# Two-layer adaLN block on one Trainium2 core: the modulation is computed inside the layer-0 program, and the zero stores are issued by ScalarE

## The chip, the cores and the metric

The kernel runs on one core of a Trainium2 chip. The metric is the device time of one execution in microseconds (us). The engines are called by their short names: PE (TensorE), DVE (VectorE), ACT (ScalarE), POOL (GpSimd) and SP (SyncE, which here only issues DMAs). PEld is PE's weight load.

## The reference, cut to what matters

```
mod = (silu(L0_c) @ L0_wmod).reshape(6, 256)       # 256 -> 6 x 256, one vector per layer
sa, ca, ga, sb, cb, gb = mod
ga = (2 * (ga >= 0) - 1) * max(|ga|, 0.25)         # gb likewise
h = layernorm(x) * (1 + ca) + sa
x = x + ga * decaying_linear_attention(h)          # sigmoid keys and queries, Wv, Wo
h = layernorm(x) * (1 + cb) + sb
x = x + gb * moe(h)                                # 8 experts, the best two of each token
# layer 1: its own c and wmod, another attention, and a block of softmax attention and four experts
```

x has 4096 tokens of 256 numbers. Everything is float32.

## The kernel before

The program is a row of blocks. All engines meet at the end of each.

1. `setup` (lines 95 to 190) computes the modulation of both layers. SP loads six arrays: the vector c, `wmod` of both layers (3 MB), Wv and Wo of layer 0, Wo and its bias of layer 1. All six count up one semaphore, and ACT waits for all of them before it computes `silu_c`. DVE copies it 128 wide into `silu_rep`. PE multiplies it with `wmod` twice: as rows (line 132, 24 matmuls, the gates and layer 1's `sb1`, `cb1`), and as columns (line 141, 64 matmuls with one column each, the shifts and scales `modc`). It also multiplies Wv with Wo (line 148). DVE then forms the gates (lines 159 to 174), `modc` (177 to 180), the folded `wv0` (184), and scales `wo1` and `bo1` (187, 188).
2. `fronts` (lines 206 to 651) is layer 0 up to the scatter. It works on eight chunks of 512 tokens in a software pipeline of twelve steps. In step a, PE transposes the normalised chunk a (line 349), projects it to keys and queries (380) and to values (398); chunk a-1 goes through scores, state update and output (356, 363, 390, 414, 416); chunk a-2 through its second transpose and the gate logits (407, 432); chunk a-3 through the ranking matmul (440). DVE normalises (503), turns (586, 570), updates the state (614) and x (625), and computes the places of chunk a-4's tokens (`carry_over`, `positions`, line 557 writes `pos`). ACT does the other half of the evacuations (456, 462, 469, 473, 478).
   POOL's queue has, in each step: the eight indirect DMAs that scatter chunk a-4's rows to `xs` (322; the first ones wait for all zero stores), the scaling of one expert's W2 by the gate (327, eight in all, in steps 1 to 8), `rstd_of(0, a+2)` and `rstd_of(1, a-1)` (308, 310: the reciprocal square roots for the two normalisations). SP loads x and the constants, then issues 16 stores of zeros to `xs` (289, 2.1 MB each), and only then stores the scaled W2 of one expert after the other and loads the next but one (292, 295). DVE sets the `zeros` tile with a memset (572) before its first work.
3. `experts_pass` reads `xs` by blocks of 256 rows; then layer 1 follows. The change does not touch any of it.

The order of each queue is written out by hand. Every wait is for a count of a semaphore.

Of the kernel before, what the change touches and what calls it, by code (L numbers as in the profile page):

```python
# [26 lines left out]
P = 128  # L27
T = 4096
D = 256
# [65 lines left out]
def setup(nc, d, s):  # L95

    with ExitStack() as ctx:
        sb = lambda n, sh, dt=F32: ctx.enter_context(nc.sbuf_tensor(n, sh, dt))
        sem = lambda n: ctx.enter_context(nc.semaphore(n))
        psum = [ctx.enter_context(nc.psum_tensor(f"set_ps{i}", [P, 512], F32)) for i in range(8)]  # L100
        wmod = sb("wmod", [P, 2, KH, 6 * D])
        cvec = sb("cvec", [P, 2, KH])
        silu_c = sb("silu_c", [P, 2, KH])
        silu_rep = sb("silu_rep", [P, 2, KH, P])
        wvT = sb("wvT", [P, KH, D])
        wo0 = sb("wo0", [P, KH, D])
        raw = sb("gate_raw", [P, 4, D])
        sign = sb("gate_sign", [P, 4, D])
        size = sb("gate_size", [P, 4, D])
        loaded, silu_done, rep_done, mod_done, cols_done = (sem(x) for x in  # L110
            ("mod_loaded", "silu_done", "rep_done", "mod_done", "cols_done"))
        raw_done, sign_done, gates_done, wv_done, fold_done = (sem(x) for x in
            ("raw_done", "sign_done", "gates_done", "wv_done", "fold_done"))
        with nc.Block() as block:
            @block.sync
            def _(sp):
                for dst, src in ((cvec, d["cvec"]), (wmod, d["wmod"]), (wvT, d["wvT"]), (wo0, d["wo0"]),
                                 (s["wo1"], d["wo1"]), (s["bo1"], d["bo1"])):
                    sp.dma_start(dst[:], src).then_inc(loaded, 16)

            @block.scalar
            def _(act):
                act.wait_ge(loaded, 96)
                nc.scalar.activation(silu_c[:], cvec[:], ACT.Silu).then_inc(silu_done, 1)

            @block.tensor
            def _(pe):
                pe.wait_ge(rep_done, 1)
                for layer in range(2):
                    for n in range(3):  # L130
                        for k in range(KH):
                            last = nc.tensor.matmul(psum[3 * layer + n][:], silu_rep[:, layer, k, :],
                                                    wmod[:, layer, k, n * 512:(n + 1) * 512],
                                                    start=k == 0, stop=k == KH - 1)
                last.then_inc(mod_done, 1)
                for layer in range(2):
                    for i, m in enumerate((0, 1, 3, 4)):
                        for h in range(KH):
                            col = (layer * 4 + i) * KH + h
                            for k in range(KH):  # L140
                                last = nc.tensor.matmul(
                                    psum[6][:, col:col + 1],
                                    wmod[:, layer, k, m * D + h * P:m * D + (h + 1) * P],
                                    silu_c[:, layer, k:k + 1], start=k == 0, stop=k == KH - 1)
                last.then_inc(mod_done, 1)
                for h in range(KH):
                    for k in range(KH):
                        last = nc.tensor.matmul(psum[7][:, h * D:(h + 1) * D], wvT[:, k, h * P:(h + 1) * P],
                                                wo0[:, k, :], start=k == 0, stop=k == KH - 1)
                last.then_inc(wv_done, 1)  # L150

            @block.vector
            def _(v):
                v.wait_ge(silu_done, 1)
                nc.vector.tensor_copy(silu_rep[:].rearrange("p a b c -> p (a b) c"),
                                      merged(silu_c[:]).unsqueeze(2).to_broadcast([P, 2 * KH, P])).then_inc(rep_done, 1)
                v.wait_ge(mod_done, 1)

                nc.vector.tensor_copy(raw[:, 0, :], psum[1][:, 0:D])
                nc.vector.tensor_copy(raw[:, 1, :], psum[2][:, D:2 * D])  # L160
                nc.vector.tensor_copy(raw[:, 2, :], psum[4][:, 0:D])
                nc.vector.tensor_copy(raw[:, 3, :], psum[5][:, D:2 * D])
                nc.vector.tensor_copy(s["sb1"][:], psum[4][:, D:2 * D])
                nc.vector.tensor_scalar(s["cb1"][:], psum[5][:, 0:D], 1.0, None, ALU.add).then_inc(raw_done, 1)
                v.wait_ge(raw_done, 1)

                nc.vector.tensor_scalar(sign[:], raw[:], 0.0, 2.0, ALU.is_ge, ALU.mult)
                nc.vector.tensor_scalar(size[:], raw[:], -1.0, None, ALU.mult).then_inc(sign_done, 1)
                v.wait_ge(sign_done, 1)
                nc.vector.tensor_tensor(size[:], size[:], raw[:], ALU.max).then_inc(sign_done, 1)  # L170
                v.wait_ge(sign_done, 2)
                nc.vector.tensor_scalar(size[:], size[:], 0.25, None, ALU.max).then_inc(sign_done, 1)
                v.wait_ge(sign_done, 3)
                nc.vector.scalar_tensor_tensor(s["gates"][:].rearrange("p a b -> p (a b)"), merged(sign[:]), -1.0,
                                               merged(size[:]), ALU.add, ALU.mult).then_inc(gates_done, 1)
                v.wait_ge(mod_done, 2)
                nc.vector.tensor_copy(s["modc"][:], psum[6][:, 0:16]).then_inc(cols_done, 1)
                v.wait_ge(cols_done, 1)
                for i in (1, 3, 5, 7):
                    nc.vector.tensor_scalar(s["modc"][:, KH * i:KH * i + KH], s["modc"][:, KH * i:KH * i + KH], 1.0, None, ALU.add)  # L180
                v.wait_ge(gates_done, 1)
                v.wait_ge(wv_done, 1)
                for h in range(KH):
                    nc.vector.scalar_tensor_tensor(s["wv0"][:, h, :], psum[7][:, h * D:(h + 1) * D], 1.0 - DECAY,
                                                   s["gates"][:, 0, :], ALU.mult, ALU.mult)
                for k in range(KH):
                    nc.vector.tensor_tensor(s["wo1"][:, k, :], s["wo1"][:, k, :], s["gates"][:, 2, :], ALU.mult)
                nc.vector.tensor_tensor(s["bo1"][:], s["bo1"][:], s["gates"][:, 2, :], ALU.mult)
                nc.vector.tensor_copy(s["gb1"][:], s["gates"][:, 3, :]).then_inc(fold_done, 1)
                v.wait_ge(fold_done, 1)  # L190

# [12 lines left out]
def fronts(nc, d, s):  # L206
# [6 lines left out]
    with ExitStack() as ctx:  # L213
# [11 lines left out]
        zeros = sb("zeros", [P, ZROWS * D])  # L225
        w2 = sb("w2", [P, 2, W2ROW])
        stats, mv, rstd = ([sb(f"{n}{k}", sh) for k in range(2)] for n, sh in
                           (("stats", [P, TILES, 6]), ("mv", [P, TILES, 2]), ("rstd", [P, TILES])))
        xh1 = sb("xh1", [P, TILES, D])
        xh2 = sb("xh2", [P, XR, TILES, D])  # L230
        hT = sb("hT", [P, KH, CH])
        h2T = sb("h2T", [P, KH, CH])
# [5 lines left out]
        state = sb("state", [P, RING, KH * D])  # L238
        log, pr, mask = (sb(n, [P, TILES, E0]) for n in ("log", "pr", "mask"))
# [27 lines left out]
             "pos_ready", "zero_stored", "w2_scaled", "w2_stored", "tab_seq"))  # L267
        x_loaded = [sem(f"x_loaded{c}") for c in range(NC)]
        w2_loaded, scattered = ([sem(f"{n}{i}") for i in range(2)] for n in ("w2_loaded", "scattered"))
        X = s["xres"]  # L270
        small = ((wkq, d["wkq"]), (bkq, d["bkq"]), (s["ident"], d["ident"]), (maskT, d["maskT"]), (dcol, d["dcol"]),
# [3 lines left out]
        with nc.Block() as block:  # L275
            @block.sync
            def _(sp):
                x_dram = d["x"].rearrange("(c t p) n -> p c t n", t=TILES, p=P)
                sp.dma_start(X[:, 0], x_dram[:, 0]).then_inc(x_loaded[0], 16)
                for dst, src in small:  # L280
                    sp.dma_start(dst[:], src).then_inc(loaded, 16)
                for c in range(1, NC):
                    sp.dma_start(X[:, c], x_dram[:, c]).then_inc(x_loaded[c], 16)
# [4 lines left out]
                for i in range(ZDMAS):  # L288
                    sp.dma_start(rows[i], zeros[:]).then_inc(zero_stored, 16)
# [10 lines left out]
            def _(g):  # L300
# [32 lines left out]
                for i in range(2):  # L333
                    g.wait_ge(scattered[i], 16 * TILES * NC)
# [1978 lines left out]
```

## Time and profile before

| | us |
|---|---|
| median of 3 runs | 2633.72 |
| the 3 runs | 2634.74, 2633.72, 2627.93 |
| profiled execution, its own time | 2628.4 |
| its span in the trace | 2626.7 |
| `setup`, from the start to the barrier behind it | 42.1 |
| `fronts`, from there to the first DMA of `experts_pass` | 275.5 |

The page of the profile gives PE 93% of the span, ACT 57%, DVE 34%, POOL 16%. In the page's forty slices (65.7 us each) PE shows 5, 9 and 8 tenths in the first three slices and nine tenths in the slice behind them, then 9, 9, 9, 6 tenths. The time from 317.65 us on belongs to parts that stay as they are. The trace is read below by stretches of the first 320 us.

### The profile page before, as it was taken

What the parts mean: (1) busy time and instruction counts of PE and PEld (TensorE: products, weight loads), DVE (VectorE), ACT (ScalarE), POOL (GpSimd) and SP (SyncE); (2) the same over time, 40 slices, a digit from 0 to 9 for tenths busy, and PEclk for the clock granted to TensorE, in tenths of its full rate; (3) what the DMA queues carried; (4) which work ended last, traced back from release to release, by engine and by line L of the source; (5) the groups of instructions that cost most, each with busy time, mean ns of one, the idle gap of its engine ahead of it and who ended that gap; (6) DMA issues with size and microseconds to landing.
All of it is one profiled execution on the core that took longest, in us unless ns stands there. A gap on an engine that the chain in (4) does not pass through costs nothing.

```text
span 2626.7 us, 36340 instructions
## 1 busy us (share of the span) xinstructions
PE 2439.3 (93%) x13932; PEld 1475.4 (56%) x13932; DVE 904.8 (34%) x2010; ACT 1498.7 (57%) x2160; POOL 411.2 (16%) x442
## 2 busy tenths in 40 slices
PE   5989399996978879999999999999999999999999
PEld 3768288884546653222222222222226888888888
DVE  3656322223748783201311130112123333334332
ACT  0323022221536668999999999999995322322331
POOL 1144500004614431000100010010010000000000
PEclk8999599997989989999999999999999999999999
DMA  5952376662202343211321131011003000000000
GB/s 181 430 204 83 119 252 234 233 234 85 78 23 88 108 144 91 68 33 41 99 59 43 50 94 42 19 34 58 15 5 149 25 25 0 25 25 25 25 9 8
DMA packets 109760, 233.78 MB, mean 89 GB/s; under 512 B 17268, under 2 KB 55412, under 8 KB 106756
## 3 DMA queue, kind: packets, MB, share of 16 engines
q1 hardware_dynamic: 103444, 214.68, 24.4%
q0 software_dynamic: 6144, 16.79, 2.1%
q8 instruction: 111, 1.82, 0.3%
q14 instruction: 61, 0.50, 0.1%
HBM read 133.89 MB, written 97.58 MB: 88 GB/s over the span
## 4 chain that ended last, share of the span: by engine, by line
PE 35%; ACT 24%; issue 7%; DVE 4%; POOL 1%; DVEq 0%; ACTq 0%; POOLq 0%
ACT pq_prob L1851 23%; PE pq_ps L1723 6%; PE pq_ps L1706 5%; PE pq_ps L1707 5%; PE pq_ps L1708 5%; PE pq_ps L1621 4%; PE pq_ps L1603 3%; PE pq_ps L1479 1%; POOL pq_prob L1455 1%; PE pq_ps L1525 1%; PE pq_ps L1681 1%; PE pq_ps L1732 1%; DVE pq_headsq L1979 0%; PE pq_ps L1548 0%; DVE pq_xh L1965 0%
## 5 line engine op out<-in xcount | busy, mean ns | idle before, releaser
L1851 ACT ACTIVATE pq_prob<-pq_ps 128x1024 f32<-128x1024 f32 (+3 forms) x1152 | 986.9, 1126 | 31.3 <-PE pq_ps L1603 25.3
L1621 PE MATMUL pq_ps<-pq_prob,s_vx 128*17 128x512 f32 (+3 forms) x4608 | 568.9, 566 | 11.3 <-POOL pq_prob L1455 9.2
L1603 PEld LDWEIGHTS pq_ps<-pq_qst,pq_kst 50*128 50x128 f32 x2304 | 207.7, 184 | 568.2 <-ACT pq_prob L1851 523.9
L1603 PE MATMUL pq_ps<-pq_qst,pq_kst 50*128 50x512 f32 (+3 forms) x2304 | 491.7, 466 | 17.1 <-ACT pq_prob L1851 13.2
L1455 POOL TENSOR_SCALAR_AFFINE_SELECT pq_prob<-pq_prob 128x512 f32<-128x512 f32 x128 | 86.0, 672 | 889.4 <-ACT pq_prob L1851 889.4
L2017 DVE RECIPROCAL pq_out_n<-pq_den 128x512 f32<-128x512 f32 x32 | 107.3, 3352 | 279.2 <-DMA pq_den<-den 279.2
L2011 DVE COPY pq_o_sb<-pq_ps 128x512 f32<-128x512 f32 x32 | 21.9, 686 | 494.7 <-PE pq_ps L1621 494.4
L1621 PEld LDWEIGHTS pq_ps<-pq_prob,s_vx 128*17 128x17 f32 x4608 | 76.5, 95 | 158.8 <-issue 127.3
L763 ACT ACTIVATE ex_hid<-ex_u,ex_w 128x256 f32<-128x256 f32 x78 | 32.7, 470 | 216.6 <-PE ex_u L724 216.6
L1883 ACT ACTIVATE f_ha<-pq_ps 128x512 f32<-128x512 f32 x96 | 57.4, 598 | 158.3 <-PE pq_ps L1708 158.1
L724 PE MATMUL ex_u<-ex_xT,ex_w 128*128 128x256 f32 x624 | 142.1, 381 | 0.0
L737 PE MATMUL ex_d<-ex_w,ex_hid 128*128 128x256 f32 x624 | 140.9, 379 | 0.0
L2176 DVE SCALAR_TENSOR_TENSOR s_xres<-pq_ps,pq_f_we,s_xres 128x192 f32<-128x192 f32 x128 | 47.3, 412 | 259.4 <-PE pq_ps L1723 259.4
L737 PEld LDWEIGHTS ex_d<-ex_w,ex_hid 128*128 128x128 f32 x624 | 118.6, 190 | 16.1
L724 PEld LDWEIGHTS ex_u<-ex_xT,ex_w 128*128 128x128 f32 x624 | 116.4, 192 | 14.4
L875 POOL DMA_INDIRECT lk_yg<-xs,s_pos x64 | 61.9, 966 | 329.6 <-POOLq L203 311.2
L774 DVE TENSOR_SCALAR ex_hid<-ex_u,ex_w 128x256 f32<-128x256 f32 x78 | 34.1, 479 | 159.6 <-PE ex_u L724 159.6
L1723 PE MATMUL pq_ps<-f_downs,f_hb 128*128 128x192 f32 x512 | 85.8, 326 | 0.0
L1723 PEld LDWEIGHTS pq_ps<-f_downs,f_hb 128*128 128x128 f32 x512 | 83.5, 190 | 0.7
L1883 ACT ACTIVATE f_hc<-pq_ps 128x512 f32<-128x512 f32 x48 | 28.7, 598 | 86.1 <-PE pq_ps L1708 86.0
L1707 PE MATMUL pq_ps<-f_pA,f_wrest 128*128 128x512 f32 x192 | 74.8, 390 | 0.0
L1706 PE MATMUL pq_ps<-f_pA,f_wrest 128*128 128x512 f32 x192 | 74.8, 389 | 0.0
(331 smaller groups left out, 3598.3 us busy)
## 6 DMA issues: line engine op xcount, KB each, us to landing
xs<-l_zeros SPq DMA_DIRECT2D x16, 2176.0 KB, 49.3
ex_w<-w2s SPq DMA_DIRECT2D x39, 640.0 KB, 5.8
ex_w<-in_w SPq DMA_DIRECT2D x39, 514.0 KB, 3.8
ex_xt<-xs SPq DMA_DIRECT2D x39, 256.0 KB, 2.7
xs<-ex_y SPq DMA_DIRECT2D x39, 256.0 KB, 2.5
kT<-pq_turned SPq DMA_DIRECT2D x8, 1024.0 KB, 4.3
qT<-pq_turned SPq DMA_DIRECT2D x8, 1024.0 KB, 4.1
pq_kst<-kT SPq DMA_DIRECT2D x64, 128.0 KB, 2.9
```

What stands on the lines that cost most here:

```text
L724: last = nc.tensor.matmul(ps_u[2 * (n % 2) + j // 2][:, j % 2, :], w1[:, n % WR, k * H0 + j * P:k * H0 + (j + 1) * P], xT[:, n % 2, k, :], ...
L737: last = nc.tensor.matmul(ps_d[n % 2][:, t, :], hid[:, n % 2, k, t * P:(t + 1) * P], w2[:, n % WR, k * D:(k + 1) * D], start=k == 0, stop= ...
L1455: nc.gpsimd.affine_select(out=blk, in_=blk, compare_op=ALU.is_ge, fill=0.0, base=0, pattern=[[0, GH], [1, P]], channel_multiplier=-1).then ...
L1603: last = nc.tensor.matmul(ps[:, 2 * pair_of[m] + a, q0:], kst[g % 2][64 * a:64 * a + 50, pair, kc * CH + j * P:kc * CH + (j + 1) * P], qst ...
L1621: last = nc.tensor.matmul(ps[32 * h:32 * h + VW, 6 + u % 2, q0:], vx[:, kc, j, (g * GH + h) * VW:(g * GH + h + 1) * VW], prob[:, n % RING, ...
L1706: nc.tensor.matmul(up_ps[u % 4], weight(name, 0, k, j), parts[src][:, 0, k, :], start=k == 0, stop=False)
L1707: nc.tensor.matmul(up_ps[u % 4], weight(name, 1, k, j), parts[src][:, 0, k, :], start=False, stop=False)
L1708: last = nc.tensor.matmul(up_ps[u % 4], weight(name, 0, k, j), parts[src][:, 1, k, :], start=False, stop=k == kt - 1)
L1723: last = nc.tensor.matmul(down_ps[p][:, t % 2, :], plain[src][:, k, t * P:(t + 1) * P], downs[:, e, k, :], start=k == 0, stop=k == HT - 1)
L1851: nc.scalar.activation(prob[:, n % RING, 2 * pair:2 * pair + 2, q0:], ps[:, 2 * pair_of[m]:2 * pair_of[m] + 2, q0:], ACT.Exp).then_inc(exp ...
L1883: nc.scalar.activation(plain[dst][:, j, :], up_ps[u % 4], ACT.Silu if fn == "silu" else ACT.Gelu).then_inc(act_read, 1)
L2017: nc.vector.reciprocal(out_n[:], den[:]).then_inc(rec_ready, 1)
```

## The change

`setup` is taken out. Its work for layer 0 goes to the head of `fronts`, its work for layer 1 to the end of it. The new orders are these (cut to the core; waits that say nothing new are left out):

```diff
 SP
+ load cvec; wmod[0] parts sa,ca (0.5 MB); X[0]; ident; wmod[0] parts ga, gb; wvT; wo0
  load the small constants                         (nine, ident is above)
+ load X[1]; wmod[0] parts sb,cb
  load X[2..7]; w2[0], w2[1]
- 16 stores of zeros
+ load wo1, bo1; wait cols_done 2, rows_done 1; load wmod[1] (1.5 MB, into the same tile)
  for each expert: wait w2_scaled, store, wait w2_stored, load the next but one
 POOL
+ memset(zeros); memset(halfneg); memset(state)
  each step:
    scatter chunk q        (first: wait for all zero stores)
-   scale w2[e]
    rstd_of(0, a+2); rstd_of(1, a-1)
+   scale w2[e]
 PE
+ wait silu_done, ab_loaded: columns((0, 1))        # 8 matmuls, sa and ca of layer 0
+ rows_of(2), rows_of(5)                            # 4 matmuls, gates of layer 0
+ 8 matmuls Wv x Wo
  steps; in step 0, between the projections and the values:
+     wait sig_done 4, wv_ready, de_loaded: columns((3, 4))     # 8 matmuls, sb and cb
  after the last step:
+     wait one_loaded: rows_of(2), rows_of(5), rows_of(3, two wide), columns((0, 1))   # layer 1
 ACT
+ wait c_loaded: Silu
+ wait cols_ready 1
  step a: exp; hT;
+     if a < 4: 4 x dma_start(rows[i], zeros)       # the zero stores, 16 in all
+               (in step 0 behind zero_set and x_loaded[1])
      ktok; sigmoids; vt; h2T
 DVE
- memset(zeros)
+ spread_silu(0); keep_columns(1)
  stats_of(0, 0); normalise(0, 0)
+ keep_gates(0); fold wv0; spread_silu(1)
  stats_of(0, 1)
  each step:
    hT; carry_over(q);
+   positions(q)                                    # was behind aT
    normalise(1, c); aT;
-   positions(q)
    ... ; state update;
+   in step 0: keep_columns(2)
    ...
  table
+ keep_gates(1); sb1; cb1; keep_columns(3); scale wo1, bo1; gb1
```

`keep_columns` is a copy from PSUM and an add of 1 on a few columns. `keep_gates` is the chain of lines 159 to 174 on 512 columns:

```
v.wait_ge(rows_done, layer + 1)
nc.vector.tensor_copy(gate_raw[:], bank[3][:]).then_inc(raw_ready, 1)
nc.vector.tensor_scalar(gate_sign[:], gate_raw[:], 0.0, 2.0, ALU.is_ge, ALU.mult)
nc.vector.tensor_scalar(gate_size[:], gate_raw[:], -1.0, None, ALU.mult)
nc.vector.tensor_tensor(gate_size[:], gate_size[:], gate_raw[:], ALU.max)
nc.vector.tensor_scalar(gate_size[:], gate_size[:], 0.25, None, ALU.max)
nc.vector.scalar_tensor_tensor(s["gates"][:, 2 * layer:2 * layer + 2, :], gate_sign[:], -1.0, gate_size[:], ALU.add, ALU.mult)
```

The scatters count on four semaphores in place of two, one for each slot of `xh2`.

## Rows read from the trace of the kernel before

**Rows 1.** Stages: length, busy us of PE, PEld, DVE, ACT, POOL; clock, DMA, GB/s

```profile
54.60:69.40 14.80, 13.23 (x32) 7.00 (x32) 4.57 (x14) 4.30 (x7) 4.28 (x4) 0.82 1.06 406
...
118.14:143.69 25.55, 25.55 (x134) 20.23 (x134) 17.26 (x64) 9.05 (x13) 1.27 (x2) 1.00 1.00 428
143.69:179.19 35.50, 27.56 (x135) 21.41 (x134) 17.88 (x71) 9.05 (x13) 17.51 (x16) 0.90 0.52 180
179.19:204.74 25.55, 25.55 (x135) 20.23 (x134) 18.19 (x71) 9.05 (x13) 13.27 (x13) 1.00 0.36 119
...
277.60:308.00 30.40, 6.59 (x30) 5.95 (x28) 13.78 (x87) 1.01 (x2) 23.38 (x24) 0.50 0.28 99
308.00:320.70 12.70, 0.00 (x1) 0.00 (x1) 0.00 (x0) 0.00 (x0) 0.00 (x0) 0.50 0.15 39
```

**Rows 2.** Timeline of the first block: start us, length us, instruction, idle before it

```profile
1.26 0.42 SPq L119 DMA_DIRECT2D wmod<-in_wmod  x1
...
14.04 0.20 ACT L124 ACTIVATE silu_c<-cvec 128x4 f32<-128x4 f32 x1 [11.96 <-DMA s_bo<-in_bo]
...
27.28 8.71 PE L141 MATMUL set_ps<-silu_c,wmod 128*128 128x1 f32 x64
...
27.48 0.42 DVE L159 COPY gate_raw<-set_ps 128x256 f32<-128x256 f32 x1 [12.77 <-PE set_ps L132]
...
32.91 1.23 DVE L174 SCALAR_TENSOR_TENSOR s_gates<-gate_sign,gate_size 128x1024 f32<-128x1024 f32 x1
...
35.85 3.76 PE L148 MATMUL set_ps<-wo,wvT 128*128 128x256 f32 x8
...
39.72 0.75 DVE L184 SCALAR_TENSOR_TENSOR s_wv<-set_ps,s_gates 128x256 f32<-128x256 f32 x2 [3.11 <-PE set_ps L148]
```

**Rows 3.** Timeline of the second block's beginning, step 0

```profile
42.17 0.39 SPq L279 DMA_DIRECT2D s_xres<-in_x  x1
42.33 0.53 POOL L303 MEMSET l_state<- 128x512 f32 x1
...
46.75 1.34 DVE L485 BATCH_NORM_STATS2 l_stats<-s_xres 128x6 f32<-128x256 f32 x4
...
54.62 5.91 PE L380 MATMUL l_ps<-l_hT,l_wkq 128*128 128x512 f32 x7 [0.99 <-DVE l_hT L586]
...
64.24 3.62 PE L398 MATMUL l_ps<-s_wv,l_hT 128*128 128x256 f32 x16
64.44 0.69 ACT L469 ACTIVATE l_kqT<-l_ps,l_bkq 128x512 f32<-128x512 f32 x1 [1.03 <-PE l_ps L380]
```

**Rows 4.** Waits in the second block: engine, line, releaser, us in total, times, longest

```profile
POOL l_w L327 <- DMA l_w<-in_w: 37.5, 2, 33.8
...
DVE l_xh L503 <- POOL l_rstd L310: 16.6, 5, 13.8
```

**Rows 5.** Timeline of steps 2 and 3: scaling and normalisation, together and apart

```profile
96.16 2.90 POOL L327 TENSOR_TENSOR l_w<-l_w,s_gates 128x1280 f32<-128x1280 f32 x1
96.23 3.96 DVE L503 TENSOR_SCALAR l_xh<-s_xres,l_mv,l_rstd 128x256 f32<-128x256 f32 x4 [0.63 <-POOL l_rstd L310]
...
120.72 1.38 DVE L503 TENSOR_SCALAR l_xh<-s_xres,l_mv,l_rstd 128x256 f32<-128x256 f32 x4 [0.30 <-POOL l_rstd L310]
```

**Rows 6.** SP's issue of the zero stores: the first nine, the tenth, the eleventh

```profile
54.70 6.83 SPq L289 DMA_DIRECT2D xs<-l_zeros  x9
...
61.57 8.88 SPq L289 DMA_DIRECT2D xs<-l_zeros  x1
...
70.49 4.48 SPq L289 DMA_DIRECT2D xs<-l_zeros  x1
```

**Rows 7.** Timeline of steps 8 to 11 and the end of the block

```profile
260.12 3.69 PE L390 MATMUL l_ps<-l_vk,l_ktok 128*128 128x256 f32 x16 [1.38 <-ACT l_ktok L462]
...
277.61 1.10 POOL L322 DMA_INDIRECT xs<-l_xh,s_pos  x1 [2.42 <-DVE s_pos L557]
...
296.62 0.19 DVE L650 CAST s_table<-l_tab 1x78 uint32<-1x78 f32 x1
```

More of the change, by code:

```diff
@@ L91, in merged @@
     return ap.rearrange("p a b -> p (a b)")
[L95 to L190, printed above, removed]
@@ L224, in fronts @@
         halfneg = sb("halfneg", [P, TILES])
-        zeros = sb("zeros", [P, ZROWS * D])
+        wmod = sb("wmod", [P, KH, 6 * D])
+        cvec = sb("cvec", [P, 2, KH])
+        silu_c = sb("silu_c", [P, 2, KH])
+        silu_rep = sb("silu_rep", [P, KH, P])
+        wvT = sb("wvT", [P, KH, D])
+        wo0 = sb("wo0", [P, KH, D])
+        gate_raw, gate_sign, gate_size = (sb(n, [P, 2 * D]) for n in ("gate_raw", "gate_sign", "gate_size"))
         w2 = sb("w2", [P, 2, W2ROW])
@@ L285, in _ @@
                     sp.dma_start(w2[:, e], d["w2"][:, e]).then_inc(w2_loaded[e], 16)
-                sp.wait_ge(zero_set, 1)
-                rows = d["xs"].rearrange("(i p r) n -> i p (r n)", p=P, r=ZROWS)
-                for i in range(ZDMAS):
-                    sp.dma_start(rows[i], zeros[:]).then_inc(zero_stored, 16)
+                sp.dma_start(s["wo1"][:], d["wo1"]).then_inc(fold_loaded, 16)
+                sp.dma_start(s["bo1"][:], d["bo1"]).then_inc(fold_loaded, 16)
+                sp.wait_ge(cols_done, 2)
+                sp.wait_ge(rows_done, 1)
+                sp.dma_start(wmod[:], d["wmod"][:, 1]).then_inc(one_loaded, 16)
                 for e in range(E0):
@@ L300, in _ @@
             def _(g):
+                g.memset(zeros[:], 0.0).then_inc(zero_set, 1)
                 g.memset(halfneg[:], -0.5).then_inc(const_set, 1)
@@ L442, in _ @@
                         last.then_inc(rank_done, 1)
+                layer = 1
+                pe.wait_ge(one_loaded, 16)
+                pe.wait_ge(rep_done, 2)
+                pe.wait_ge(x1_ready, 2 * NC)
+                pe.wait_ge(state_ready, TILES * NC)
+                rows_of(2, 1, bank[3][:, 0:D])
+                rows_of(5, 1, bank[3][:, D:2 * D]).then_inc(rows_done, 1)
+                rows_of(3, 2, bank[4][:]).then_inc(one_rows, 1)
+                columns((0, 1), bank[2][:, 0:4])
             @block.scalar
             def _(act):
-                act.wait_ge(loaded, 16 * len(small))
+                act.wait_ge(c_loaded, 16)
+                nc.scalar.activation(silu_c[:], cvec[:], ACT.Silu).then_inc(silu_done, 1)
+                act.wait_ge(loaded, 16 * len(small) + 16)
+                act.wait_ge(cols_ready, 1)
                 for step in range(STEPS):
@@ L456, in _ @@
                         nc.scalar.activation(hT[:, 0, :], bank[0][:], ACT.Identity, bias=s["modc"][:, 0:1], scale=s["modc"][:, 2:3]).then_inc(hT_act, 1)
+                    if a == 0:
+                        act.wait_ge(zero_set, 1)
+                        act.wait_ge(x_loaded[1], 16)
+                        rows = d["xs"].rearrange("(i p r) n -> i p (r n)", p=P, r=ZROWS)
+                    if a < ZDMAS // 4:
+                        for i in range(4 * a, 4 * a + 4):
+                            act.dma_start(rows[i], zeros[:]).then_inc(zero_stored, 16)
                     if live(b):
@@ L575, in _ @@
                 normalise(0, 0)
+                keep_gates(0)
+                v.wait_ge(wv_done, 1)
+                v.wait_ge(gates_ready, 1)
+                for h in range(KH):
+                    last = nc.vector.scalar_tensor_tensor(s["wv0"][:, h, :], bank[4][:, h * D:(h + 1) * D], 1.0 - DECAY, s["gates"][:, 0, :],
+                                                          ALU.mult, ALU.mult)
+                last.then_inc(wv_ready, 1)
+                spread_silu(1)
                 v.wait_ge(x_loaded[1], 16)
                 stats_of(0, 1)
-                v.wait_ge(loaded, 16 * len(small))
+                v.wait_ge(loaded, 16 * len(small) + 16)
                 nc.vector.tensor_scalar(carry[:, 0, :], iota[:], float(STRIDE), None, ALU.mult).then_inc(carried, 1)
@@ L650, in _ @@
                 done(nc.vector.tensor_copy(s["table"][:], tab[:]))
+                keep_gates(1)
+                v.wait_ge(one_rows, 1)
+                nc.vector.tensor_copy(s["sb1"][:], bank[4][:, 0:D])
+                nc.vector.tensor_scalar(s["cb1"][:], bank[4][:, D:2 * D], 1.0, None, ALU.add).then_inc(one_kept, 1)
+                keep_columns(3, 8, bank[2][:, 0:4])
+                v.wait_ge(gates_ready, 2)
+                v.wait_ge(fold_loaded, 32)
+                for k in range(KH):
+                    nc.vector.tensor_tensor(s["wo1"][:, k, :], s["wo1"][:, k, :], s["gates"][:, 2, :], ALU.mult)
+                nc.vector.tensor_tensor(s["bo1"][:], s["bo1"][:], s["gates"][:, 2, :], ALU.mult)
+                nc.vector.tensor_copy(s["gb1"][:], s["gates"][:, 3, :]).then_inc(one_ready, 1)
+                v.wait_ge(one_ready, 1)
     release(nc, handles)
```

116 lines of the change are left out of this document (98 added, 18 removed).

## Prediction, made before the changed kernel ran

> **What bounds the kernel now.** I read the table by stages first. From 54.60 us on, the steps of the second block are PE-bound: steps 3 and 5 last 25.55 us each with PE busy 25.55 of them. Step 4, from 143.69 to 179.19, lasts 35.50 us with PE busy 27.56: about 10 us are lost there. From 277.60 to 308.00 PE is nearly idle and POOL is busy 23.38 of 30.40 us: that stretch is the row of scatters, and 12.70 us more go until PE has work in the next block [rows 1]. Then the timelines. In the first block nothing starts before 14.04, when ACT sees the last of six loads; the block ends with DVE work, and the second starts at 42.17 [rows 2, 3]. Last the waits, for step 4: DVE waits 13.8 us at its normalisation for a reciprocal square root of POOL, and POOL waited 33.8 us for the reload of W2 [rows 4], which stands in SP's queue behind the zero stores. So three things of the first 320 us are open to this change: the first block with its wait, the stall in step 4, and POOL's tail.
>
> **Sum against what time.** The durations are of an execution of 2628.4 us (span 2626.7, 1.7 around it). The median of the runs is 2633.72 and two of three lie near 2634, one near 2628. I put the sum on 2631, the mean of these four executions; what is between it and the median is in the range. A difference under 0.3% (8 us) is no change here.
>
> **The head.** Issue of a load costs SP about 0.47 us. The loads now wait one by one. c is first, so Silu is done near 3.5. The next load, 0.5 MB, is issued at 1.26 as `wmod` was [rows 2]. In the old second block a load of that size was issued at 42.17 and used at 46.75, 4.6 us later [rows 3], so I put it at 5.9. Eight column matmuls at 8.71/64 = 0.136 us each [rows 2], doubled since PE comes from idle, are 2.2 us; the copy and the add 0.6: 8.7. X[0] is there by then. POOL's memset of zeros is 4352 columns against 512 in 0.53 us [rows 3], 4.5 us: done before its first square root is asked for. From the first statistics to the first projection was 46.75 to 54.62, 7.87 us [rows 3], a chain of DVE and POOL, and it stays. Into DVE's queue inside of it go the gates, half as wide as before: the old chain ran from 27.48 to 34.14, 6.7 us, so 3.3; the fold of `wv0`, 0.75 [rows 2]; and a copy, 0.25: 4.3 us. PE's gate and Wv matmuls (3.76 us for the latter [rows 2]) end at about 13.8, beside the normalisation, and cost nothing; were they late, the fold would wait for them by as much. First projection at 8.7 + 7.9 + 4.3 = 20.9 in place of 54.62: **33.7 us saved**. If the loads land 2 us sooner 35.7, if they land 4 us later 29.7.
>
> **Step 0.** The values now wait for all four sigmoids and eight column matmuls. The last sigmoid ends at 65.13, the values began at 64.24 [rows 3]: 0.9 + 8 x 0.136 = **2.0 us lost**, between 1.1 (sigmoids early) and 3 (slow clock).
>
> **Zero stores on ACT.** Sixteen issues, four in a step. SP issued nine in 6.83 us; the tenth took 8.88 and the eleventh 4.48 [rows 6], near the 5.1 us that 2.2 MB take at 428 GB/s [rows 1]. So about nine may be outstanding before the issuer is held. On ACT four are issued each 24 us, and 4 x 2.2 MB at 428 GB/s [rows 1] take 20.8 us: never more than six outstanding. Four issues at SP's price for one load, 0.42 [rows 2] and a gap, are 2 us of ACT in front of `ktok`. ACT is busy 9.05 of 25.55 us [rows 1], and `ktok` is needed only when the projections end, some 6 us later. Cost 0. If the queue held only four, each further issue would cost 4.48: that is a rival. The Trainium skill (DMA: Bandwidth & Descriptors, Issuing engines are not separate DMA queues) says that DMAs of all issuers interleave on the same 16 engines and that another issuer only saves issue time; by it the zero stores are done no sooner for being on ACT, and my sum, which takes no gain of bandwidth, is the same.
>
> **Step 4.** Two things take its stall away. `rstd_of` stands before the scaling in POOL's queue, and the reload of W2 no longer stands behind 16 zero stores. What is late next is the first scatter, since it waits for all zero stores, and `rstd_of` of step 4 is queued behind it. Bytes until then: loads 8.5 MB, zeros 34.8, `wmod[1]` 1.5, five transfers of W2 3.3: 48.1 MB. The first 8.5 need some 24 us (slow start); the other 39.6 at 428 GB/s 92.5: done at 116. Step 4 begins at 143.69 - 33.7 + 2.0 = 112, its places are ready at 115, eight scatters take 10 us, and the square roots are wanted at 137.5: the zeros have until about 126. So the stall goes whole: 35.50 - 25.55 = **10.0 us saved**, 0 at the other end. It takes 390 GB/s or less to be late; the stretch with mixed loads ran at 406 [rows 1].
>
> **Scaling behind the square roots.** POOL's scaling now begins at the moment when DVE has its square root and starts the second normalisation. The trace has this meeting once: with the scaling at 96.16 the four instructions of line 503 took 3.96 us, in step 3 without it 1.38 [rows 5]. So DVE loses 2.6 us in each of steps 3 to 9, and `positions`, now ahead, may be held too. The skill (SBUF — State Buffer, Who interferes with whom) says of this meeting that one side blocks fully and that a DVE instruction with two SBUF inputs meets POOL's reads as well; by it the places would be held until the scaling ends, and 3.6 us would stand for 2.6. In steps 3 to 7 PE has 25.55 us of its own work and DVE 17 to 18 [rows 1]; I follow the delay down DVE's queue and find it used up before PE's output matmuls want the state. Cost 0 there, at most 2.6 x 5 = 13 (a rival). In step 8 there are no projections: PE's line 390 starts at 260.12 just behind `ktok` [rows 7] and needs the masked scores, which DVE makes behind the normalisation. There the delay goes into the chain statistics, square root, scaling, scatter of chunk 5. That scatter started at 277.61 and from it to 308.00 POOL is the bound [rows 7]; positions moved forward give 1 us back, the scaling of 2.9 us now stands behind the square root and not before it. **3 us lost**, between a gain of 0.4 (no delay) and a loss of 6.
>
> **Layer 1 at the end.** PE's matmuls run while POOL scatters. DVE ends its table at 296.81 [rows 7], 2.6 to 6 later now, and adds 3.3 + 0.8 + 0.4 + 1.5 = 6 us: 305 to 309 on the old clock, against POOL's end at 308 + 3 = 311. Cost 0; at worst DVE ends 1 us behind POOL, and POOL's drain, part of the 12.70 us [rows 1], covers it.
>
> **Sum.** -33.7 + 2.0 - 10.0 + 3 = -38.7: 2631 - 38.7 = **2592**. Best bounds: -35.7 + 1.1 - 10 - 0.4 = -45. Worst: -29.7 + 3 + 0 + 6 = -20.7.
>
> **Rivals.**
> - *The stall moves to the first scatter.* The zeros end late, at 136 or more, so POOL's square roots are late and DVE waits in step 5. For it: the DMA engines would be full from 15 to 116 us without a gap. Against: 10 us of slack. Then only the 10 us are lost: 2602.
> - *DVE becomes the bound in steps 3 to 7.* For it: the delay comes at the start of the step, ahead of the state update, in one piece. Against: 7 us of idle DVE in a step [rows 1]. 13 us more: 2605.
> - *ACT is held by its queue (slower than before).* If each of four issues took 4.48 us, 17.9 a step, 7.8 are hidden (2 now empty before `ktok`, 6 to the end of the projections) and 10 are lost in steps 1 to 3, 6 in step 0: 36, so 2628. From 5.2 us per issue on it costs more than 38.7; with SP's loads taking their share of the engines, 6 us an issue gives 4 x 6 - 7.8 = 16 in three steps and 12 in one, 60: 2652. Against: nine were outstanding on SP before it was held [rows 6].
> - *Warm PE.* PE works in the head now; if the clock is then granted in full, step 0's projections take less: from 54.62 the first seven took 5.91 us, 0.84 each, and the other nine 3.7 up to 64.24, 0.41 each [rows 3]. Sixteen at the faster price are 6.6 us in place of 9.6: 3 more saved, 2589.
>
> **Chances.** Forecast with warm or cold PE 0.68; stall at the scatter 0.13; DVE bound 0.11; ACT held 0.06, of which half slower; something else about no change 0.02. Faster 0.93, same 0.03, slower 0.04. The range takes in the best bound with the fast end of the runs (2628 - 45 = 2583) and both middle rivals with the slow end (2605 + 3): 2582 to 2608.
>
> **What the profile will show.** First projection near 21; ACT's issues under 1 us each; step 4 of 25 to 26 us; POOL's first scatter at 115 to 117, not after 126; line 503 at about 4 us in every step; first scatter of chunk 5 about 39 us earlier than 277.61; first DMA of the next block at about 279 in place of 317.65. I am wrong if the projections start after 26, if an ACT issue takes 4 us, or if PE shows gaps in steps 3 to 7.

## The result, and the profile after

The changed kernel takes **2594.02 us** (median of 4 runs, 2592.92 to 2595.84) against 2630.98 (4 runs, 2627.93 to 2634.74): a ratio of 0.986 with a 95% interval of 0.9842 to 0.9877, 37 us less. The forecast was 2592, of 2582 to 2608. The profiled execution has a span of 2592.4 us, 34.3 less than the 2626.7 of before. The ledger below is made of those two spans.

| place | before | after | gain | predicted |
|---|---|---|---|---|
| first projection | 54.62 | 21.77 | 32.85 | 33.7 |
| from there to step 1 | 14.81 | 19.40 | -4.59 | -2.0 |
| steps 1 to 3 | 74.26 | 74.26 | 0.00 | 0 |
| step 4 | 35.50 | 25.54 | 9.96 | 10.0 |
| steps 5 to 7 | 76.65 | 76.65 | 0.00 | 0 |
| step 8 to the first scatter of chunk 5 | 21.77 | 25.95 | -4.18 | -3 |
| from there to the first DMA of `experts_pass` | 40.04 | 40.77 | -0.73 | 0 |
| the rest | 2309.05 | 2308.06 | 0.99 | 0 |
| sum | 2626.7 | 2592.4 | 34.3 | 38.7 |

The table by stages answers to [rows 1]: start and end, length, busy time of PE, PEld, DVE, ACT and POOL with the number of their instructions, then PE's granted clock, the DMA share and GB/s.

```profile
21.77:41.17 19.40, 17.00 (x49) 10.01 (x49) 4.91 (x16) 3.94 (x6) 1.67 (x3) 0.77 1.01 428
89.88:115.43 25.55, 25.55 (x135) 20.25 (x134) 19.80 (x64) 8.83 (x13) 5.39 (x5) 1.00 1.00 425
115.43:140.97 25.54, 25.54 (x134) 20.24 (x134) 20.10 (x71) 9.05 (x13) 13.51 (x13) 1.00 0.47 177
217.62:243.57 25.95, 16.49 (x94) 14.59 (x93) 20.32 (x73) 2.33 (x5) 16.17 (x15) 0.84 0.17 67
243.57:274.53 30.96, 15.26 (x60) 12.45 (x60) 20.47 (x105) 1.01 (x2) 23.57 (x24) 0.56 0.30 119
```

Step 4 (115.43 to 140.97) is PE-bound now, as step 3 is. Step 0 has the clock at 0.77. PE's and SP's timelines of the head answer to [rows 2, 3]:

```profile
5.94 3.55 PE L269 MATMUL l_ps<-l_silu_c,l_wmod 128*128 128x1 f32 x16 [5.94 <-DMA l_wmod<-in_wmod]
...
21.77 9.84 PE L338 MATMUL l_ps<-l_hT,l_wkq 128*128 128x512 f32 x16 [5.74 <-issue]
32.43 2.02 PE L269 MATMUL l_ps<-l_silu_c,l_wmod 128*128 128x1 f32 x16 [0.82 <-issue]
34.31 5.28 PE L362 MATMUL l_ps<-s_wv,l_hT 128*128 128x256 f32 x16
```

```profile
10.57 10.88 SPq L207 DMA_DIRECT2D s_xres<-in_x  x6
21.50 18.48 SPq L209 DMA_DIRECT2D l_w<-in_w  x2
```

The first load of `wmod` is there at 5.94, the predicted 5.9. Silu is computed at 2.48 and the first statistics of x at 9.80, in place of 14.04 and 46.75 [rows 2, 3]: of the 36.95 us gained up to there, 11.56 are the wait for the six loads, the rest is the work of the old first block and its end. From there to the first projection are 11.97 us in place of 7.87. No run takes these parts one by one; they are read from the timelines. ACT's issues of the zeros and POOL's first scatter answer to [rows 6] and [rows 4]:

```profile
15.79 2.40 ACTq L439 DMA_DIRECT2D xs<-l_zeros  x4
...
65.45 4.99 ACTq L439 DMA_DIRECT2D xs<-l_zeros  x4
```

```profile
117.49 2.90 POOL L258 TENSOR_TENSOR l_w<-l_w,s_gates 128x1280 f32<-128x1280 f32 x1
124.38 1.24 POOL L248 DMA_INDIRECT xs<-l_xh,s_pos  x1 [3.99 <-DMA xs<-l_zeros]
```

ACT is never held for long: 2 to 5 us for four issues, 1.70 for the longest single one. The scatter waits 3.99 us for the last zeros, 124.38 in place of the predicted 115 to 117, still inside the slack that was put at 126. Layer 1's part lies beside the scatters, the last of which is issued at 273.57: in the timelines PE's last matmul of it and DVE's last copy are

```profile
263.66 1.84 PE L269 MATMUL l_ps<-l_silu_c,l_wmod 128*128 128x1 f32 x16
```

```profile
270.16 0.29 DVE L685 COPY s_gb<-s_gates 128x256 f32<-128x256 f32 x1
```

### The profile page after: what moved, and what is told of

Same layout as the page of the kernel before. It is cut to its first block, busy times and chain, and to the rows that moved or that the text cites. A ratio compares the mean times of both kernels' runs of the same rounds, so it can differ in the third digit from the quotient of the medians.

```text
span 2592.4 us, 36326 instructions
## 1 busy us (share of the span) xinstructions
PE 2432.0 (94%) x13912; PEld 1476.2 (57%) x13912; DVE 921.0 (36%) x2014; ACT 1498.6 (58%) x2160; POOL 415.2 (16%) x443
## 4 chain that ended last, share of the span: by engine, by line
PE 35%; ACT 25%; issue 8%; DVE 4%; POOL 1%; DVEq 0%; ACTq 0%; POOLq 0%
ACT pq_prob L1887 24%; PE pq_ps L1759 6%; PE pq_ps L1742 5%; PE pq_ps L1743 5%; PE pq_ps L1744 5%; PE pq_ps L1657 4%; PE pq_ps L1639 3%; PE pq_ps L1515 1%; POOL pq_prob L1491 1%; PE pq_ps L1561 1%; PE pq_ps L1717 1%; PE pq_ps L1768 1%; DVE pq_headsq L2015 0%; PE pq_ps L1584 0%; DVE pq_xh L2001 0%
```

## The experiments

Line numbers are those of the changed kernel. The runs fall in three groups, each with the kernel before beside it on one chip: `cols_late`, `hT_first`, `scale_first` and `scale_between` (before: 2630.7), `zeros_sp`, `zeros_sp_scale_first`, `between_w2act` and `best` (2630.5), `burst`, `late`, `w2act` and `three` (2631.3). The changed kernel ran only in the comparison above. Rows are of one profiled execution. The medians lie up to 5.2 us from the time of the profiled execution (in `scale_between` 17 us), and the part behind the first DMA of `experts_pass`, the same in all 14 kernels, lasts 2307.7 to 2311.7 us in their profiles; so differences under 5 us are read from the rows.

**What removed the stall of step 4.** The change undid two causes at once: W2's reload behind the zero stores in one queue, and the scaling ahead of the square roots in POOL's. Three kernels put back one or both. `scale_first` moves the scaling (line 258) ahead of both `rstd_of` in POOL's queue and leaves DVE's order as it is; `zeros_sp` lets SP issue the 16 stores, behind its loads of x and W2; `zeros_sp_scale_first` does both. The edit of `zeros_sp`:

```diff
 SP
+ wait zero_set; 16 stores of zeros
  load wo1, bo1; ... load wmod[1]
 ACT
- if a < ZDMAS // 4: four stores of zeros
```

> The changed kernel with POOL's old order: the scaling of W2 before the two square roots, zero stores still on ACT. Theory (the stall of step 4 went because the zero stores left SP's queue, so the reload of W2 is in time; the new order of POOL only costs in the tail): step 4 is 25.55 us as in the changed kernel, line 488 falls to 1.4 us in most steps, the first scatter of chunk 5 is 4 us earlier than 243.57; total 2590. Rival (it was the order in POOL's queue that took the stall away): step 3 or 4 is 5 to 10 us longer, total 2596 to 2600.

> The changed kernel with the 16 zero stores back on SP, behind the loads of x and W2 as before the change; POOL keeps the new order (scaling last). Theory (the new order in POOL's queue alone takes the stall of step 4 away; ACT as issuer is worth nothing for it): no stall, steps 3 to 5 of 25.1 to 25.6 us, total within 2 us of the changed kernel, 2592 to 2597, and less spread between runs, because W2 is loaded ahead of the zeros in the same queue. Rival (the stores must leave SP's queue): step 4 is 5 to 10 us longer, total 2599 to 2604.

> The changed kernel with the zero stores back on SP and POOL's old order (scaling before the square roots): of the change only the modulation and the place of the positions are left. Theory (the stall comes from both together: the reload of W2 behind 16 zero stores and a square root behind the scaling): a stall of 3 to 10 us in step 4, less 4 us that the tail gets back; total 2593 to 2600. Rival (the stall went with the earlier start of everything): no stall, total 2590.

| | median | 95% interval of the ratio | step 4 | chunk 5's scatter |
|---|---|---|---|---|
| changed kernel | 2594.02 | 0.9842 to 0.9877 | 25.54 | 243.57 |
| `scale_first` | 2597.22 | 0.9859 to 0.9913 | 25.54 | 239.95 |
| `zeros_sp` | 2598.01 | 0.9857 to 0.989 | 25.55 | 245.90 |
| `zeros_sp_scale_first` | 2598.57 | 0.9862 to 0.9895 | 35.10 | 245.54 |

The waits of the last one, engine and line, releaser, then us in total, times, longest:

```profile
POOL l_w L258 <- DMA l_w<-in_w: 33.4, 1, 33.4
```

```profile
DVE l_xh L485 <- POOL l_rstd L240: 15.5, 5, 12.4
```

The stall of 9.55 us is back only when both causes are. Either half of the change would have removed it; the prediction gave both the credit together. The medians show less than the rows: `zeros_sp_scale_first` loses 9.6 us in step 4, but with the old order the scaling doesn't meet DVE in the tail (21.3 us from step 8 to chunk 5's scatter in place of 25.95), and its step 1 began 3 us earlier, so that the scatter is 2 us late and not 9.6. The expected total of `scale_first`, 2590, was missed: one of its four runs took 2610.16, and why isn't shown. For `zeros_sp` 2592 to 2597 were expected.

**Step 0.** `cols_late` puts the eight column matmuls of `sb`, `cb` behind the values; `hT_first` lets DVE write its half of `hT` of step 0 before the gates.

```diff
 PE, step 0
- columns((3, 4), bank[4][:, 0:4])
  values
+ columns((3, 4), bank[4][:, 0:4])
```

```diff
 DVE, head
+ hT[:, 1, :] of chunk 0
  keep_gates(0)
```

> The changed kernel with one edit: in step 0 the eight column matmuls for sb and cb stand behind the value matmuls, not between projections and values. Theory 1 (their wait for the fourth sigmoid and their length are what step 0 lost): step 0, first projection to next step's transposes, falls from 19.40 us to about 17, since PE idles 1.6 us there anyway; total 2591 to 2592. Theory 2 (the small matmuls also let PE's clock fall, so that the values took 5.28 us in place of 3.62): the values take 3.6 again and step 0 takes about 15.3; total 2590. Rival (nothing on the path, step 0 waits for data): 19.4 us still.

> The changed kernel with one edit: DVE turns chunk 0 (its half of hT) before the gates, the fold and the statistics of chunk 1. Theory (DVE's queue order holds the first projection; PE is idle 16.0 to 21.8): the first projection starts at 17.0 to 17.5 in place of 21.77 and all behind it moves with it, total 2589 to 2590. Rival (the DMA queue sets the pace: the zero stores end at 124 in any case and the first scatter waits for them): the steps move but step 5 gets a wait; the gain shrinks to 0 to 2 us.

`cols_late` took 2597.11 (interval of the ratio 0.9854 to 0.9889), `hT_first` 2595.13 (0.9852 to 0.9887). In the rows both did what they were to do: from the first projection to step 1 `cols_late` needs 14.96 us (21.55 to 36.51), nearly the 14.81 of before; in `hT_first` the first projection is at 16.57. Chunk 5's scatter came 3.8 and 7.7 us sooner, at 239.75 and 235.91. The spans of the two profiled executions are 2.5 and 4.5 us shorter than the changed kernel's (the last blocks, which nobody changed, come out 1.3 and 3.2 us longer in them), but the medians show no gain; totals of 2590 to 2592 and of 2589 to 2590 were expected. In both profiles POOL stood at the first load of W2, for 22.2 and 23.8 us, without harm; the next heading shows a run where such a wait did harm. Whether the slower runs of these two kernels lost their time there isn't shown.

The ledger's 4.59 us of step 0 come apart by the starts of the instructions. From the first projection to the next matmuls are 10.66 us (21.77 to 32.43) and were 9.62 (54.62 to 64.24): 1.04 lost, most of it the wait for the fourth sigmoid. The column matmuls take 1.88 until the values begin. From the values to step 1 are 6.86 us and were 5.19: 1.67 lost, since the values take 5.28 us and not 3.62. In `cols_late`, whose projections are as long as the changed kernel's, all three are gone but 0.15 us: the second theory.

The last of the three is PE's clock. The kernel `late` (below) has step 0 untouched, and its values take 3.70. The table by stages of two microseconds shows both, first the changed kernel:

```profile
24.00:26.00 2.00, 2.00 (x3) 0.67 (x2) 1.29 (x7) 0.44 (x1) 0.50 (x2) 0.50 0.96 403
26.00:28.00 2.00, 2.00 (x4) 0.85 (x3) 0.00 (x0) 0.24 (x1) 0.76 (x1) 0.68 1.04 441
...
34.00:36.00 2.00, 2.00 (x8) 1.73 (x8) 0.33 (x2) 0.00 (x0) 0.00 (x0) 0.53 1.04 442
36.00:38.00 2.00, 2.00 (x7) 1.59 (x7) 0.10 (x1) 0.00 (x0) 0.00 (x0) 0.62 0.98 414
```

then `late`:

```profile
24.00:26.00 2.00, 2.00 (x5) 0.91 (x4) 1.02 (x6) 0.69 (x1) 0.77 (x2) 0.79 1.00 422
26.00:28.00 2.00, 2.00 (x6) 0.81 (x5) 0.00 (x0) 0.69 (x1) 0.49 (x1) 1.00 1.04 442
...
34.00:36.00 2.00, 2.00 (x11) 1.75 (x10) 0.75 (x1) 0.28 (x1) 0.00 (x0) 1.00 1.04 440
```

From the first projection to step 1 `late` needs 16.64 us, 2.76 less than the changed kernel, at two places: its clock goes from the lower level (1.2 GHz) to the upper (2.4 GHz) sooner, so that the column matmuls begin 9.58 us behind the first projection and not 10.66, and it doesn't fall again behind the columns, which is 1.58 us in the values (0.10 are the columns themselves). Ahead of it PE had done nearly the same in both: little from 16 to 21 us, then the projections without a pause, the first of them at the lower level. What decides whether the clock falls again isn't shown. `hT_first` shows what the pause ahead of the projections costs. PE is idle 0.95 us there and not 5.74, the clock is at 1.00 when the projections begin (0.50 from 22 to 24 us in the changed kernel), and they take 7.10 us in place of 9.84:

```profile
16.57 7.10 PE L338 MATMUL l_ps<-l_hT,l_wkq 128*128 128x512 f32 x16 [0.95 <-ACT l_hT L432]
```

**The scaling and DVE, and who loads W2.** `scale_between` puts the scaling between the two square roots, so that it runs while DVE waits for PE; `w2act` lets ACT issue the first two loads of W2 ahead of its zeros; `between_w2act` does both.

```diff
 POOL, each step
  rstd_of(0, a + 2)
- rstd_of(1, b)
  scale W2
+ rstd_of(1, b)
```

```diff
-SP:  load w2[0], w2[1]
+ACT, ahead of step 0:  load w2[0], w2[1]
```

> The changed kernel with the scaling of W2 between POOL's two square roots: behind the one for chunk a+2, before the one for chunk a-1, which is the last of a step. Theory (the meeting of scaling and second normalisation costs 4.2 us in steps 8 and 9): line 488 takes 1.4 us in each step, the cast of the places 0.2 and not 2.5, the first scatter of chunk 5 starts 5 to 6 us earlier than 243.57; total 2588 to 2589. Rival (POOL's row of scatters bounds the tail whatever DVE does): the first scatter of chunk 5 stays within 1 us, total 2593 to 2594.

> The scaling between the two square roots, as in the run scale_between, and the first two loads of W2 issued by ACT ahead of the zero stores, not by SP beside them. Theory (the one run of 2610 and the POOL wait of 43 us there came from loads on SP's queue that get a small share of the DMA engines while ACT's large zero stores run; the loads land before the stores or only in a gap between two batches): W2 lands within 15 us of its issue in every run, no wait of POOL for it above 1 us, all runs within 4 us of each other, total 2588. Rival (W2's transfer is slow for another reason): again waits of 20 to 40 us and a spread of 10 us or more.

> The changed kernel with the first two loads of W2 issued by ScalarE ahead of its zero stores; the scaling stays behind both square roots. Theory (the gain of the version that had this and the scaling between the square roots comes from the place of the scaling, since here the stall of step 4 was gone already and the early W2 feeds nothing that waited long): W2 lands in about 9 us, and the time is that of the changed kernel within 2 us, 2594. Rival (the early W2 is the gain, since SyncE's queue is free of it and X arrives sooner): 2589.

| | median | 95% interval of the ratio | step 8 to chunk 5's scatter |
|---|---|---|---|
| changed kernel | 2594.02 | 0.9842 to 0.9877 | 25.95 |
| `scale_between` | 2592.93 | 0.983 to 0.9865 | 19.6 |
| `w2act` | 2595.94 | 0.9851 to 0.9884 | 25.97 |
| `between_w2act` | 2588.61 | 0.9831 to 0.9865 | 19.65 |

`w2act` and `between_w2act` differ in the place of the scaling alone: 7.3 us in the medians (from two of the groups, whose kernels before lie 0.8 us apart), 6.3 in the tail. The time of `w2act` is within 2 us of the changed kernel's, so the early W2 alone is worth nothing here. DVE's timeline shows the meeting, in the changed kernel twice (POOL's scaling runs from 219.71 and from 240.34, 2.9 us each):

```profile
220.17 2.49 DVE L542 CAST s_pos<-l_posf 128x8 uint32<-128x8 f32 x1
222.57 1.56 DVE L488 TENSOR_SCALAR l_xh<-s_xres,l_mv,l_rstd 128x256 f32<-128x256 f32 x4
...
240.80 2.48 DVE L542 CAST s_pos<-l_posf 128x8 uint32<-128x8 f32 x1
243.19 1.56 DVE L488 TENSOR_SCALAR l_xh<-s_xres,l_mv,l_rstd 128x256 f32<-128x256 f32 x4
```

and in `between_w2act`, where POOL is idle by then:

```profile
220.13 0.17 DVE L542 CAST s_pos<-l_posf 128x8 uint32<-128x8 f32 x1
...
236.77 0.17 DVE L542 CAST s_pos<-l_posf 128x8 uint32<-128x8 f32 x1
236.85 1.57 DVE L488 TENSOR_SCALAR l_xh<-s_xres,l_mv,l_rstd 128x256 f32<-128x256 f32 x4
```

A cast of eight numbers takes 2.49 us beside the scaling and 0.17 without: DVE stood still for 2.3 us. It is not line 488 that is held in the tail, as in [rows 5], but the cast ahead of it. In steps 2 and 3, where no places are computed yet, line 488 is the one held (3.94 and 3.95 us); in steps 4 to 7 it is two small instructions of the places, without cost in time, since PE is busy all through:

```profile
118.21 2.33 DVE L537 TENSOR_TENSOR l_mine<-l_eq,l_place 128x32 f32<-128x32 f32 x2
```

The Trainium skill (SBUF — State Buffer, Who interferes with whom) calls the port pair that DVE shares with GpSimd an exclusive lock; the trace agrees, one instruction held until the scaling ends.

`scale_between` alone is another matter. It has runs of 2588.3, 2589.6, 2596.3 and, profiled, 2610.0. In that profile POOL's timeline reads

```profile
88.92 2.88 POOL L256 TENSOR_TENSOR l_w<-l_w,s_gates 128x1280 f32<-128x1280 f32 x1 [43.17 <-DMA l_w<-in_w]
```

POOL stood 43 us at the first load of W2 with a square root queued behind it, and step 2 lasted 50.66 us in place of 25.10. In `between_w2act` POOL has no such wait; its four runs still spread over 6.6 us, where 4 were expected. How long the loads took from issue to landing, in the changed kernel, in `scale_between`, and in `between_w2act`:

```profile
L209 SPq DMA_DIRECT2D l_w<-in_w x2: 483/9218/17954, 21.5 to 39.5; - x2
...
DMA to landing us min/median/max: 19.8/25.4/31.1
```

```profile
DMA to landing us min/median/max: 56.5/63.7/70.9
```

```profile
L422 ACTq DMA_DIRECT2D l_w<-in_w x2: 387/464/540, 13.2 to 13.6; - x2
...
DMA to landing us min/median/max: 7.9/8.9/9.9
```

640 KB need 7 to 10 us ahead of the zeros and, over all kernels, 17 to 71 beside them. (In `zeros_sp`, where SP's queue has the loads first and the zeros behind them, W2 needs 9.1 to 9.2.) The view of DMA queues from 37 to 42 us of the changed kernel says why (q10 is ACT's with the zeros, q1 is SP's; then packets, MB, share):

```profile
q10 hardware_dynamic: 121, 1.97, 91.7%
q1 hardware_dynamic: 128, 0.12, 7.1%
```

Both queues have work, and both get nearly the same number of packets, 121 and 128; but those of the zeros have 16 KB and those of the loads 1 KB. From 26 to 42 us they are 408 packets with 6.42 MB and 413 with 0.41 MB: the loads get 26 of 427 GB/s. When W2 lands goes with when ACT issues the second four stores, in kernels whose W2 stands at one place of SP's queue:

| | second four stores issued | W2 from issue to landing |
|---|---|---|
| `scale_first` | 42.83 | 16.7 to 29.3 |
| changed kernel | 41.84 | 19.8 to 31.1 |
| `late` | 38.81 | 43.3 to 56.7 |
| `scale_between` | 38.39 | 56.5 to 70.9 |
| `cols_late` | 37.17 | 57.3 to 67.8 |
| `hT_first` | 33.91 | 60.2 to 66.0 |

Four stores need some 21 us of the DMA engines. The sooner the next four follow, the shorter the gap in which the loads have them alone; so a step 0 made faster, or one at the higher clock, makes W2 later. The gap is there in the changed kernel, where from 42 to 44 us SP's queue moves 598 packets with 0.71 MB and ACT's 13; in `scale_between`, whose second four came 3.5 us sooner, SP's moves 50 packets with 0.05 MB in the same time. The Trainium skill (DMA: Bandwidth & Descriptors, Queues, rings and completion order) says that an engine takes turns between the queues that it has work for, one packet at a time; the trace agrees, 408 packets beside 413. No run changed the packets' size.

**The slack of the zeros, and the depth of the queue.** `late` issues the last four stores in step 4 in place of step 3; `burst` all sixteen in step 0.

```diff
- if a < ZDMAS // 4:  four stores
+ late:   if a in (0, 1, 2, 4):  four stores
+ burst:  if a == 0:  sixteen stores
```

> The changed kernel with the fourth batch of zero stores issued in step 4 in place of step 3. Theory (the first scatter has slack to about 14 us behind the start of step 4, and GpSimd's square roots behind it are what is late next): the stores end near 137, the scatter starts 12 to 14 us later than the 124.4 of the changed kernel, VectorE waits some 8 us for its square root in step 4 or 5, and the time is 6 to 10 us above the changed kernel, 2600 to 2604. Rival (the places where GpSimd is late are covered by other work): 2594.

> The changed kernel with all sixteen zero stores issued by ScalarE in step 0, one behind the other, in place of four in each of four steps. Theory (a queue takes about nine such stores before its issuer is held; four at a time never reach that): the first nine or ten issues take under 2 us together with the rest free, the others 4 to 6 us each, some 35 us in which ScalarE is held in front of step 0's first sigmoids; 8 us of it are hidden, so the time is 20 to 30 us above the changed kernel, 2615 to 2625. Rival (the issuer is never held, the spread over four steps has no use): 2594, and each issue under 1 us.

`late`: 2608.1, of two runs (2605.32 and 2610.89; interval of the ratio 0.9895 to 0.9936). POOL's timeline, DVE's wait in step 5, and the row of step 5:

```profile
140.09 1.24 POOL L248 DMA_INDIRECT xs<-l_xh,s_pos  x1 [22.73 <-DMA xs<-l_zeros]
```

```profile
DVE l_xh L488 <- POOL l_rstd L236: 11.5, 1, 11.5
```

```profile
137.95:174.75 36.80, 27.53 (x134) 21.38 (x134) 20.77 (x71) 9.05 (x13) 22.50 (x23) 0.86 0.27 100
```

A scatter that starts 27.7 us behind the start of step 4 costs 11.25 us of step 5, so 16.4 us behind are free (an estimate: each us beyond them is taken to cost one); the prediction put 14. The changed kernel starts it 8.95 behind. The span is 10.9 us above that of the changed kernel: 11.25 by this stall, 3.0 back since step 1 began that much earlier, and 2.7 behind the first DMA of `experts_pass`, where nothing differs. The mechanism is the expected one; the wait was put at 8 us and the total at 2600 to 2604.

`burst`: 2628.01 (0.998 to 1.0001), no faster than before at all. ACT's timeline:

```profile
15.33 40.70 ACTq L439 DMA_DIRECT2D xs<-l_zeros  x16
56.06 1.28 ACT L452 ACT_TABLE_LOAD   x1 [40.03 <-issue]
```

ACT was held for 40.7 us with step 0's sigmoids behind it, and step 2 begins at 94.43 in place of 64.78, 29.65 us later, of the 34 that the medians show. Half of the issues took under 0.8 us each, the longest 6.2. The price is above what the theory expected (20 to 30), the mechanism is the expected one. So the rival "ACT is held by its queue" is real, and what keeps it away is the split in four steps.

**Putting them together.** `best` has `cols_late`, `hT_first`, `between_w2act` and the scatter of chunk 0 behind step 4's square roots; `three` has `cols_late` and `between_w2act`.

> Five edits to the changed kernel together: column matmuls of sb and cb behind the values; DVE's first hT ahead of the gates; scaling between the two square roots; first W2 loads on ACT ahead of the zero stores; the scatter of chunk 0 behind step 4's square roots, so that the end of the zero stores (near 124) holds nobody. Theory: step 1 begins near 30.5 in place of 41.17, no stall in steps 4 and 5, the first scatter of chunk 5 comes 16 us earlier than 243.57; total 2578, between 2575 and 2583. Rival (the zero stores hold the pipeline in spite of it): a gap of 5 to 8 us in step 5 or 6, total 2585.

> The changed kernel with three edits: shift and scale columns behind the values in step 0, the scaling of W2 between the two square roots, the first two loads of W2 issued by ScalarE ahead of the zero stores. Theory (step 0 gives 2.6 to 4.7 us, and W2 is safe on ScalarE's queue): step 1 starts at 36.5 and the time is 2584 to 2587. Rival (whatever the head saves meets the reload of W2, which lands only when the zero stores are done): VectorE waits over 5 us for a square root in step 3 or 4, and the time is 2588 to 2594, or above.

`best` took 2596.67 (0.9857 to 0.989), `three` 2594.05 (0.9848 to 0.9881): both above `between_w2act`. The waits of `three` from 100 to 143 us, and the row of its step 4:

```profile
DVE l_xh L490 <- POOL l_rstd L234: 9.5, 1, 9.5
```

```profile
110.37:142.29 31.92, 27.36 (x134) 21.29 (x134) 18.16 (x71) 9.05 (x13) 16.37 (x14) 0.95 0.59 223
```

POOL waited 22.8 us for a reload of W2, which landed at 119.2, and the square root stood behind it. Step 4 lost 6.4 us, more than the 5 by which step 1 began sooner; in `best` POOL waited 32.3 and step 4 lost 16.9. My theory for `best` (2578) fell. POOL could go on from that reload at 119.22 in `three`, 122.43 in `best`, 119.50 in `cols_late` and 122.67 in `hT_first`: it comes when the zero stores are nearly done, however fast the head was, and with the scaling ahead of a square root a faster head only meets it earlier. Of the kernels tried, `between_w2act` is the fastest, 5.4 us under the changed kernel by the medians; its runs (2587.27 to 2593.9) and those of the changed kernel overlap at one value.

## Why the prediction was right, point by point

- **Head**: 32.85 for 33.7, right. The loads landed when computed. The load time was read from a wrong pair: the statistics at 46.75 had also waited for DVE's memset of `zeros`, which ends at 46.84; but the load itself landed 4.2 us behind its issue, so the number stands. The eight column matmuls took 3.55 us for 2.2. A float32 matmul leaves two records here, so the 64 of line 141 in [rows 2] are 32 matmuls of 0.27 us and not 64 of 0.136 (the kernel's loops have 32, and 12 in line 132, not 24; Wv with Wo are 4). The doubling "since PE comes from idle" hit the same 2.2 by luck. Measured are 0.44 each, against 0.24 in step 0 of `late`, though the clock column has 1.00 at both places; why isn't shown. First statistics 1.1 us later than computed, the way from there 0.2 shorter: 21.77 for 20.9.
- **Step 0**: 4.59 for 2.0, the term that was mis-sized most, and outside its bounds of 1.1 to 3. The wait was put at 0.9 and cost 1.04, right. The columns were put at 1.1 and cost 1.88: eight matmuls of two records, priced as eight records. The other 1.67 are PE's clock, which fell behind the columns and made the values take 5.28 us; the bound "slow clock" took in only a part of it.
- **Zero stores on ACT**: cost 0, right, and the depth of about nine was the right reason: `burst` shows the other case. What the step missed is SP. Its loads of X and W2 were taken to land; with the zeros in another queue they crawl, and SP is held 17.95 us at one issue of W2. In the changed kernel POOL never waited for them; in `scale_between` it did for the first load and in `best` and `three` for a reload, at a price, and in `cols_late`, `hT_first` and `late` for the first load over 20 us, without one. An issue was foretold to take under 1 us each: the median is 0.61, the longest 1.70.
- **Step 4**: 9.96 for 10.0, right, though each of the two causes removed would have done. The zeros end 8 us later than computed; the slack is 2 us larger than computed.
- **Steps 3 to 7**: 0, right; DVE as bound isn't seen, PE is busy 25.55 of 25.55.
- **Tail**: 4.18 for 3. That the scaling now meets DVE's work and delays chunk 5's scatter is right; the instruction is not. Line 488 was to take 4 us in every step and did so in steps 2 and 3 alone; in the tail the cast ahead of it is held, twice for 2.3 us, and I had counted one meeting.
- **Layer 1 at the end**: 0, right: DVE's last copy is at 270.16, the last scatter at 273.57.
- **The sum**: 38.7 by the forecast, 34.3 in the spans, 37 in the medians. The first DMA of `experts_pass` came at 284.34 and not near 279, the first scatter of chunk 5 34 us earlier and not 39. That 2592 lies only 2 us from 2594.02 is in part luck: the profiled execution before, from which the terms were read, was 2.7 us faster than the median of its kernel, that of the changed kernel was not, and the start from 2631 made up for it. The worst sum of the prediction's own terms, 2631 - 20.7 = 2610, lies outside its range, which ends at 2608.
- **Rivals**: the stall at the first scatter has a price of 11.25 us when it happens and was 7 us away. "Warm PE" didn't happen: PE's clock was low again when the projections began, and they took 9.84 us for 9.6. The effect itself is real: in `hT_first`, without the pause ahead of them, they took 7.10, where the rival had 6.6.

## What to carry to other kernels

When a big transfer is taken out of a queue so that small ones needn't wait behind it, look at what the small ones get beside it: here they got slower, and only the order of issue (W2 first, on the queue of the stores) made them safe, in `between_w2act`, `w2act` and `zeros_sp`. A bulk of stores from a compute engine must be split so that it never fills the queue; sixteen at once cost 34 of the 37 us gained. And where GpSimd reads and writes SBUF for some us, put it where VectorE is waiting anyway: moving one 2.9 us instruction by one place was worth 6 us here, with W2 loaded early; where W2 came late, the same order stopped DVE.

## What the runs showed of the hardware that was not expected

- A 128x8 cast on DVE took 2.49 us beside POOL's 2.9 us multiplication and 0.17 alone.
- Loads with 1 KB packets got 26 of 427 GB/s beside stores with 15.7 KB packets on another queue, packet for packet (413 and 408 in 16 us); a 640 KB load took 17 to 71 us to land, against 7 to 10 ahead of them.
- A queue that is full holds its engine at the issue: SP 17.95 us at one load, ACT 40.7 us over sixteen stores.
- PE's granted clock in step 0 differs between kernels whose head is the same: 1.00 or 0.68 from 26 to 28 us and 1.00 or 0.53 from 34 to 36 us, together worth 2.7 us of 19.4.
- A pause of 5.7 us ahead of the projections, in place of 0.95, let PE's clock fall to 0.50 and cost 2.7 us of their 9.84.
